# One tile loop over five engines for the edge sums' turn, the norm and the gate of a GNN and MoE kernel, and a slot table of single pass products

### What is the reference?

```python
xn = _layernorm(x)
x = x + _L0_gnn_ref(xn, ...) + _L0_mix_ref(xn[None], ...)[0]      # edge sums end here
x = x + _L0_ffn_ref(_layernorm(x)[None], gate_w, gate_b, ...)[0]  # norm, gate, 8 experts, top 2
...                                                               # a second layer of the same kind

# _L0_gnn_ref: per head, sum of weighted messages by destination, over the sum of weights
norm = exp_scores / (sum_exp[dst] + 1e-10)
outs = [segment_sum(messages * norm[:, hd:hd + 1], dst) for hd in range(H)]

# _L0_ffn_ref
probs = softmax(xf @ gate_w + gate_b)
top2_vals, top2_idx = top_k(probs, 2)
```

### What was edited?

The barrier between the turn stage and the gate goes, and the gate's weights are loaded a stage earlier. TensorE runs one loop of 30 steps: in step n it transposes the sums of tile n, then the normalised rows of tile n - 4 (`TURN_LAG = 4`), then makes the logits of tile n - 5. VectorE takes in step n the first reads of tile n + 1, the statistics of tile n - 2, and the division of tile n. GpSimd adds tile n to `z` and then makes the power -1/2 and the product for tile n - 3. ScalarE normalises tile n and copies tile n - 1 out of PSUM. The transposed rows get a tile of their own, `gth`. In the slot table the one-hots become fp32r (R32), the multiplication by the node's number moves to GpSimd, and the experts' bias products come behind the copy to `tabi`.

```diff
+TURN_LAG = 4
-    ohb = sb("ohb", [P, 2, GT, P], F32, s6m)
-    oha = sb("oha", [TP, 2, 2, GT, 2 * NUN], F32, s6m)
+    ohb = sb("ohb", [P, 2, 2, GT, P], R32, s6m)
+    oha = sb("oha", [TP, 2, 2, GT, 2 * NUN], R32, s6m)
...
@@ gpsimd
-        stage_end(pool, 4)
+        for n in range(NT + 3):
+            if n < NT:
+                pool.wait_ge(s["g_used"], n + 1)
+                nc.gpsimd.tensor_tensor(z[:, n, :], z[:, n, :], gout[:, n % 2, :], ALU.add).then_inc(s["z_add"], 1)
+            if n >= 3:
+                t = n - 3
+                pool.wait_ge(s["z_ve"], 2 * (t + 1))
+                me.link(pool, nc.gpsimd.tensor_tensor(rs6[:, 2, t:t + 1], rs6[:, 0, t:t + 1], mhalf[:, 0:1], ALU.pow))
+                me.join(pool)
+                nc.gpsimd.tensor_tensor(rs6[:, 3, t:t + 1], rs6[:, 1, t:t + 1], rs6[:, 2, t:t + 1], ALU.mult).then_inc(s["z_nr"], 1)
+        for g in range(NG):
+            hot_a = [TP, 2, GT, 2 * NUN]
+            pool.wait_ge(s["dve_go"], 9 + RR + g)
+            nc.gpsimd.tensor_tensor(oha[:, g % 2], oha[:, g % 2].bitcast(F32),
+                                    idf[:, g * GT:(g + 1) * GT].unsqueeze(1).unsqueeze(3).to_broadcast(hot_a), ALU.mult).then_inc(s["hot_w"], 1)
@@ tensor
-        for t in range(NT):
+        def turn_sums(t):
+
             if t >= 3:
                 pe.wait_ge(s["g_used"], t - 2)
             for k in range(MH + 1):
                 last = nc.tensor.transpose(pa[0:TP, t % 3, k * (MF + 1):(k + 1) * (MF + 1)],
                                            acc[:, k, t * TP:(t + 1) * TP], ident[0:MF + 1, 0:MF + 1])
             last.then_inc(s["g_ps"], 1)
-        stage_end(pe, 4)
...
-        turn_tile(0)
-        for n in range(NT):
-            if n + 1 < NT:
-                turn_tile(n + 1)
-            tile_logits(n)
+        for n in range(NT + TURN_LAG + 1):
+            if n < NT:
+                turn_sums(n)
+            if 0 <= n - TURN_LAG < NT:
+                turn_tile(n - TURN_LAG)
+            if n > TURN_LAG:
+                tile_logits(n - TURN_LAG - 1)
...
         for g in range(NG):
-            pe.wait_ge(s["dve_go"], 9 + RR + g)
+            pe.wait_ge(s["hot_w"], g + 1)
@@ scalar
+        for n in range(NT + 1):
+            if n < NT:
+                act.wait_ge(s["z_nr"], n + 1)
...
+                nc.scalar.activation(gate_rows(n // GT)[:, n % GT, :], z[:, n, :], ACT.Identity, bias=rs6[:, 3, n:n + 1],
+                                     scale=rs6[:, 2, n:n + 1]).then_inc(s["hn_ready"], 1)
+            if n:
+                act.wait_ge(s["t_ps"], GT + T_MOE + n)
...
+                nc.scalar.activation(hn_T(n - 1)[:, :, 0:TP], pt[:, (n - 1) % 2, 0:H * P].rearrange("p (h c) -> p h c", h=H)[:, :, 0:TP],
                                      ACT.Copy).then_inc(s["t_hi"], 1)
@@ vector
+        inverted = invert(0, sums(0))
+        for n in range(NT + 2):
+            if n + 1 < NT:
+                summed = sums(n + 1)
+            if n >= 2:
+                t = n - 2
+                dve.wait_ge(s["z_add"], t + 1)
+                me(nc.vector.bn_stats(st6[:, t % GT, :], zt(t)))
+                spread = me.value
+            if n < NT:
+                dve.wait_ge(me.sem, inverted)
+                nc.vector.tensor_tensor(gout[:, n % 2, :]..., by_feature(n)[:, 0:MH, 0:MF],
+                                        den[:, n % 2, 1, :]..., ALU.mult).then_inc(s["g_used"], 1)
+            if n + 1 < NT:
+                inverted = invert(n + 1, summed)
+            if n >= 2:
+                dve.wait_ge(me.sem, spread)
+                me(nc.vector.bn_aggr(mv6[:, t, :], st6[:, t % GT, :]))
+                me.join(dve)
+                nc.vector.tensor_scalar(rs6[:, 0, t:t + 1], mv6[:, t, 1:2], EPS, None, ALU.add).then_inc(s["z_ve"], 1)
+                nc.vector.tensor_scalar(rs6[:, 1, t:t + 1], mv6[:, t, 0:1], -1.0, None, ALU.mult).then_inc(s["z_ve"], 1)
+            if n >= GT + 6 and n % GT == 1:
+                gate_logits6(n // GT - 2)
...
-            nc.vector.tensor_tensor(oha[:, g % 2], oha[:, g % 2],
-                                    idf[:, tiles].unsqueeze(1).unsqueeze(3).to_broadcast(hot_a), ALU.mult).then_inc(s["dve_go"], 1)
```

More of the change, by code:

```diff
@@ L129 @@
 Q_MOE = NG
-Q_ROWS = Q_MOE + NG
+Q_ROWS = Q_MOE
 Q_L1 = Q_ROWS + NG
@@ L227, in build @@
     cx = sb("cx", [P, H, P], F32, s0)
+    s0.close()
+    s0 = ExitStack()
+    gth = sb("gth", [P, 2, H, P], F32, s0)
+    mv6 = sb("mv6", [TP, NT, 2], F32, s0)
+    rs6 = sb("rs6", [TP, 4, NT], F32, s0)
+    lg6 = sb("lg6", [TP, NT, NE], F32, s0)
+    gw6 = sb("gw6", [P, H, NE], F32, s0)
+    lgb6 = sb("lgb6", [TP, NE], F32, s0)
     s0.close()
@@ L372, in build @@
     wt8 = sb("wt8", [TP, NE], F32, s6m)
-    mv6 = sb("mv6", [TP, NT, 2], F32, s6m)
-    rs6 = sb("rs6", [TP, 3, NT], F32, s6m)
-    ohb = sb("ohb", [P, 2, GT, P], F32, s6m)
-    oha = sb("oha", [TP, 2, 2, GT, 2 * NUN], F32, s6m)
-    lg6 = sb("lg6", [TP, NT, NE], F32, s6m)
+    ohb = sb("ohb", [P, 2, 2, GT, P], R32, s6m)
+    oha = sb("oha", [TP, 2, 2, GT, 2 * NUN], R32, s6m)
     cc = sb("cc", [TP, NT, NE], F32, s6m)
-    gw6 = sb("gw6", [P, H, NE], F32, s6m)
-    lgb6 = sb("lgb6", [TP, NE], F32, s6m)
     s6m.close()
@@ L534, in build @@
               "msg_ld0 msg_ld1 msg_one oh_ready wm_ready ax_ready win_ps win_used "
-              "g_ps g_used out_st "
+              "g_ps g_used out_st z_add z_ve z_nr hot_w b1_go "
               "up_ps gf_done f_hi f_lo act_used "
@@ L612, in hn_T @@
     def hn_T(n):
-        return ohb[:, :, :, :].rearrange("p k j b -> p (k j b)")[:, n % 2 * 2 * P:(n % 2 + 1) * 2 * P].rearrange("p (h c) -> p h c", h=H)
+        return gth[:, n % 2]
     def hot_b(g):
-        return hn2[:, :, :].rearrange("p j d -> p (j d)").rearrange("p (k j b) -> p k j b", k=2, j=GT) if g % 2 else ohb
+        return ohb[:, g % 2]
     def gate_rows(g):
@@ L776, in _ @@
             sp.dma_start(to, of).then_inc(s["xin_ld"], 16)
+        sp.dma_start(gw6[:, :, :], a["L0_ffn_gate_w"].rearrange("(h p) e -> p h e", p=P)).then_inc(s["p6_ld"], 16)
+        sp.dma_start(lgb6[:, :], a["L0_ffn_gate_b"].rearrange("(o e) -> o e", o=1).to_broadcast([TP, NE])).then_inc(s["p6_ld"], 16)
         with sp.Fori(1, NCG // 2) as i:
@@ L789, in _ @@
         stage_end(sp, 3)
-        stage_end(sp, 4)
-        sp.dma_start(gw6[:, :, :], a["L0_ffn_gate_w"].rearrange("(h p) e -> p h e", p=P)).then_inc(s["p6_ld"], 16)
-        sp.dma_start(lgb6[:, :], a["L0_ffn_gate_b"].rearrange("(o e) -> o e", o=1).to_broadcast([TP, NE])).then_inc(s["p6_ld"], 16)
         for e in range(NE):
@@ L883, in _ @@
         sp.wait_ge(s["out_st"], 32 * NG)
-        stage_end(sp, 5)
+        stage_end(sp, 4)
     @block.gpsimd
@@ L1102, in _ @@
         head_roots(NTA, NT)
-        stage_end(pool, 5)
+        stage_end(pool, 4)
     @block.tensor
@@ L1855, in _ @@
             unit_d(end - 1, last_tile(end - 1))
-        stage_end(pe, 5)
+        stage_end(pe, 4)
     @block.scalar
@@ L2094, in _ @@
         stage_end(act, 3)
[L2095 to L2110, removed]
+        for n in range(NT + 1):
+            if n < NT:
+                act.wait_ge(s["z_nr"], n + 1)
+                if n >= 2 * GT:
+                    if n % GT == 0:
+                        act.wait_ge(s[f"row2_st{n // GT % 2}"], past[f"row2_st{n // GT % 2}"] + 32 * (n // GT // 2))
+                    act.wait_ge(s["t_ps"], T_MOE + n - GT + 1)
+                nc.scalar.activation(gate_rows(n // GT)[:, n % GT, :], z[:, n, :], ACT.Identity, bias=rs6[:, 3, n:n + 1],
+                                     scale=rs6[:, 2, n:n + 1]).then_inc(s["hn_ready"], 1)
+            if n:
+                act.wait_ge(s["t_ps"], GT + T_MOE + n)
+                if n >= 3:
+                    act.wait_ge(s["y_ps"], Y_MOE + n - 2)
+                nc.scalar.activation(hn_T(n - 1)[:, :, 0:TP], pt[:, (n - 1) % 2, 0:H * P].rearrange("p (h c) -> p h c", h=H)[:, :, 0:TP],
                                      ACT.Copy).then_inc(s["t_hi"], 1)
@@ L2115, in _ @@
         act.wait_ge(s["act_go"], ACT_GO + 1)
-        act.wait_ge(s["tab_go"], past["tab_go"] + 2)
+        act.wait_ge(s["b1_go"], 1)
         for u in range(NUN):
@@ L2258, in _ @@
                     split_upper(w + 1, part)
-        stage_end(act, 5)
+        stage_end(act, 4)
     @block.vector
@@ L2927, in invert @@
             return me.value
[L2929 to L2942, removed]
         def gate_softmax(n, tiles):
@@ L2967, in _ @@
         dve.wait_ge(s["p6_ld"], 32)
[L2969 to L2991, removed]
         def gate_logits6(g):
@@ L2997, in gate_logits6 @@
                                     lgb6[:, :].unsqueeze(1).to_broadcast([TP, GT, NE]), ALU.add).then_inc(s["y_used"], GT)
-        gate_stats(0)
+        inverted = invert(0, sums(0))
[9 more added lines that the diff above has]
+                dve.wait_ge(me.sem, inverted)
```

(25 more changed lines are left out.)

### Where does the old version spend its time?

How to read it: one execution, slowest core, us unless ns; L and a number is a source line. 1 busy time by engine, 2 the same in 40 slices (tenths; PEclk the granted TensorE clock), 3 DMA queues, 4 the chain that set the end, 5 groups by cost and what they waited for, 6 DMA issues and landing times. The chain is left out here.

```text
span 2854.1 us, 47883 instructions
## 1 busy us (share of the span) xinstructions
PE 2539.3 (89%) x16831; PEld 2356.5 (83%) x16831; DVE 1692.8 (59%) x4350; ACT 1328.8 (47%) x2855; POOL 1185.6 (42%) x1326
## 2 busy tenths in 40 slices
PE   6888999899989998988987999459799999899998
PEld 6778998899889988985667888348798899898898
DVE  4666877687768776655677132355556444544665
ACT  3334665466546654564521222222145454554687
POOL 1323553355335533557720322366654455554100
PEclk9989999999999999999975999757889899999899
DMA  4211112111211121233324545333321232333011
GB/s 108 70 35 38 44 46 61 38 45 45 60 38 45 45 61 28 57 86 85 84 58 120 155 143 145 105 110 88 90 82 31 75 99 85 90 102 94 12 46 30
DMA packets 137165, 205.25 MB, mean 72 GB/s; under 512 B 35133, under 2 KB 98429, under 8 KB 136802
## 3 DMA queue, kind: packets, MB, share of 16 engines
q0 software_dynamic: 37088, 94.23, 12.8%
q1 hardware_dynamic: 99842, 107.97, 12.7%
HBM read 168.50 MB, written 33.62 MB: 71 GB/s over the span
## 5 line engine op out<-in xcount | busy, mean ns | idle before, releaser
L924 POOL DMA_INDIRECT gat<-table,srcT x400 | 410.8, 1027 | 365.5 <-DVE m L2642 237.9
L1068 POOL DMA_INDIRECT x_rows<-table,srcT x392 | 383.5, 978 | 294.2 <-PE pg L1836 137.6
L588 PE MATMUL pa<-w,act 128*125 128x256 f32 x2400 | 358.9, 288 | 16.0 <-DVE act L2401 14.7
L588 PE MATMUL pb<-hT,w 128*128 128x378 f32 (+1 forms) x1920 | 337.0, 312 | 7.5 <-ACT gf L1907 6.1
L588 PEld LDWEIGHTS pa<-w,act 128*125 128x125 f32 x2400 | 314.1, 187 | 20.8 <-DVE act L2401 19.0
L2156 ACT ACTIVATE gf<-pb,bne 128x378 f32<-128x378 f32 (+1 forms) x320 | 193.9, 606 | 244.4 <-PE pb L588 141.9
L588 PEld LDWEIGHTS pb<-hT,w 128*128 128x128 f32 x1920 | 286.7, 189 | 11.6 <-ACT gf L1907 5.2
L1907 ACT ACTIVATE gf<-pb,b1s 128x378 f32<-128x378 f32 (+1 forms) x320 | 165.5, 517 | 115.2 <-PE pb L588 88.8
L2401 DVE TENSOR_TENSOR act<-gf,act 128x378 fp32r<-128x378 f32 (+1 forms) x320 | 154.1, 484 | 98.8 <-ACT act L1910 69.5
L588 PE MATMUL pb<-act,fw 128*128 128x378 f32 (+1 forms) x960 | 171.5, 330 | 27.0 <-ACT gf L2156 23.0
L3383 DVE TENSOR_TENSOR act<-gf,act 128x378 fp32r<-128x378 f32 (+1 forms) x180 | 87.6, 487 | 154.5 <-ACT act L2160 144.1
(11 more groups left out here) (492 smaller groups left out, 5709.8 us busy)
## 6 DMA issues: line engine op xcount, KB each, us to landing
e<-in_L_ffn_W_dram SPq DMA_DIRECT2D x40, 512.0 KB, 4.5
spill<-m SPq DMA_DIRECT2D x80, 170.0 KB
msg<-spill SPq DMA_DIRECT2D x40, 340.0 KB, 2.9
yslots<-yo SPq DMA_DIRECT2D x64, 128.0 KB
fraw<-in_L_ffn_W_dram SPq DMA_DIRECT2D x32, 256.0 KB
w1r<-in_L_mix_W_dram SPq DMA_DIRECT2D x7, 1024.0 KB, 4.9
gat<-table,srcT POOLq DMA_INDIRECT x400
x_rows<-table,srcT POOLq DMA_INDIRECT x392
```

The costliest lines, as they stand in the source:

```text
L588: mm = nc.tensor.matmul(ps, lhs(l), rhs(r), start=first and n == 0, stop=last and n == 2)
L924: pool.indirect_dma_start(out=gat[:, i % 2, c, :], out_offset=None, in_=table0, in_offset=bass.IndirectOffsetOnAxis(ap=srcT[:, i * GC + c: ...
L1068: pool.indirect_dma_start(out=x_rows[:, n % UB, c, :], out_offset=None, in_=table1, in_offset=bass.IndirectOffsetOnAxis(ap=srcT[:, at:at + ...
```

### How fast was the old version?

| what | value |
|---|---|
| median of 3 runs | 2846.92 us |
| the profiled execution's own time, and its span | 2855.82 us, 2854.1 us |
| PE, DVE, ACT, POOL busy in the span | 89%, 59%, 47%, 42% |
| granted TensorE clock, whole span | 0.925 |
| granted clock 1455 to 1465 / 1465 to 1470 / 1470 to 1570 (the stretches asked for) / 1575 to 1585 us | 1.00 / 0.56 / 0.50 / 1.00 |
| PE busy 1460 to 1495 / 1495 to 1520 / 1520 to 1540 us | 25.05 of 35 / 20.24 of 25 / 10.90 of 20 us |
| PE L1522, the two transposes of a tile in the gate | 16.2 us in 50 |
| DVE L2973 bn_stats, L2990 normalisation, each of 25 | mean 412 ns, 409 ns |
| POOL L1083, a product of 125x1 | mean 213 ns |
| POOL L1002, a product of 128x576 | mean 1153 ns |
| DVE wait for the gate's bias (DMA) behind the barrier | 4.1 us |
| DVE L3081, L3083, L3085, the three steps of a group's one-hots | mean 1.49, 0.82, 0.83 us |
| PE L1547, the slot table's products, 100 instructions, 1548.12 to 1569.7 us | 4.3 us a group |
| start of the copy to `tabi`, DVE L3096 | 1569.82 us |

### Did it help?

The kernel now needs 2.0% more time.

| | before | after |
|---|---|---|
| median of all runs | 2855.21 us (10 runs) | 2910.22 us (9 runs) |
| ratio of after to before | | 1.0203, 95% interval 1.0184 to 1.0222 |
| profiled execution: its time, its span | 2855.82, 2854.1 us | 2916.29, 2914.5 us |
| first sum transposes to last logits | 1462.33 to 1529.31 = 67.0 us | 1465.58 to 1594.22 = 128.6 us |
| last logits to the first one-hots | 15.7 us | 15.7 us |

The changed kernel is 2.0% slower: 55 us by the medians, 58 us by the ratio. The kernel before has a median of 2855.21 us over ten runs, where its first three gave 2846.92 us. The stretch between the first and the last row grew by 61.7 us, and the slot table behind it shrank by 3.8 us. The experts' stage is 3.2 us longer, and the rest shows 3.25 us more ahead of the stretch and 3.9 us less at the end.

A forecast was written before the change was run, and what follows sets the result against it. A four-engine ring was taken to bound the tile loop at 5.8 us a step, 132 us against 67; 2847 + 65 - 7 = 2905 us, shaded to 2903, range 2880 to 2920 us.

The forecast's parts named there:

- a ring of waits that spans one step: Tile loop over TensorE, VectorE, GpSimd and ScalarE: nothing overlaps between steps, so each costs the whole round, 5.8 us.
- The terms of the round: One step of the tile loop: each engine's instructions plus about 0.6 us for pipeline tails and handovers, 5.8 us in all.
- the row transposes: TensorE's transposes of a tile's normalised rows in each step: about 0.5 us at half clock.
- The handovers: Passing work between engines within a step, priced with pipeline tails: about 0.6 us.
- Filling and draining: Start and end of the tile loop: about 4 us to fill, 6 to drain, beside 21 steps taking 122 us.
- The forecast of no full clock in the stretch: Tile loop: TensorE is busy under half of each step, so no full clock was expected there.
- a hidden step of slack: Overlooked slack in the ring: TensorE's 2.2 to 2.4 us a tile sets the pace; faster by over 0.2%: chance 0.06.
- The most mis-sized term: Slot table behind the tile loop: about 3 us a group against 4.3 before, copy to the table 7 us earlier.

### Why was the prediction right, and the terms that were mis-sized?

**The main cause is a ring of waits that spans one step.** The prediction said that GpSimd makes tile t's scale only after adding tile t + 3, that this hangs on VectorE's reads of tile t + 4's sums, and that TensorE wants the scaled rows right behind those same transposes, so that a step costs the whole round. The trace of the changed kernel shows just this round: 5.72 us measured, 5.8 us forecast. The stretch grew from 67.0 to 128.6 us, by 61.7 us; 65 were forecast. In all 2903 us were forecast, 56 us over a median of 2846.92 us, and 2910.22 us measured, 55 us over the later median of 2855.21 us and 58 us by the ratio 1.0203. With the lag raised from four to six and nothing else altered, the stretch took 57.6 us and the kernel became faster than the one before (ratio 0.9958); with a lag of five it came level (1.0003); with GpSimd's power and product put ahead of its addition it was near level too (1.0022). These three runs leave the work of every engine as it is and alter only how many steps the round spans.

**The terms of the round.** TensorE was priced at 2.4 us and took 2.49, by errors that cancel: the sum transposes were priced at 1.0 and took 1.16, the row transposes 0.5 and 0.68, the logits 0.86 and 0.65. The row transposes were misread, as 50 of them in 16.2 us are 0.65 us a tile in the kernel before. VectorE was priced at 0.95 and took 0.90; GpSimd at 1.56 and took 1.44 on the chain (0.72 + 0.52 + 0.20). ScalarE was priced like its copy of the transposed rows, 0.38 us, but the normalisation with a scale and a bias for each row took 0.60. The handovers, priced at 0.6 with the pipeline's tails, took about 0.3. These misses cancel too: some 0.35 us too little for TensorE and ScalarE together, some 0.5 us too much for the rest. Filling and draining took 7.8 and 7.3 us where 4 and 6 were forecast, but there were 20 full rounds where 21 were counted.

**The clock.** The forecast of no full clock in the stretch came true: the granted clock is 0.50 in 1470 to 1580 us. It is not the cause of the loss: with a lag of six the clock was 0.50 as well, and a step cost 2.21 us, which is TensorE's own work at half clock.

**The other side.** The prediction gave a hidden step of slack as the strongest way to a faster kernel, with a stretch of 63 us and 2836 us in all. The slack was not there. Given by the lag of six it made 57.6 us and a median of 2841.39 us, so this was the right alternative to price, with a stretch 5 us too long and a total 5 us too low.

**Luck in the total.** In the two traces the stretch took 61.7 us more where 65 were forecast, the slot table 3.8 us less where 7 were, and the experts behind it 3.2 us more where nothing was. The first two misses cancel, so that the total agrees within 2 us (56 forecast, 58 by the ratio) is in part luck. In the time itself, 2903 us forecast and 2910 us measured, the miss of 7 us is no larger than what the start moved by: the later median of the kernel before is 8 us above the one that the forecast started from.

**The most mis-sized term is the slot table.** The prediction said about 3 us a group and 7 us earlier; it came 3.8 us earlier, 24.8 to 21.0 us. The instructions of TensorE did halve, 100 to 50. TensorE's products of the first, third and fifth group start at 1614.81, 1622.12 and 1628.35 us, which is 3.65 us a group and then 3.1. The chain of waits of the changed kernel from the first group's products on:

```profile
1614.81 2.36 PE pg L1566 x10
...
1617.19 1.50 DVE ohb L3076
...
1618.72 0.83 DVE oha L3079
...
1619.62 2.45 POOL oha L1042
...
1622.12 2.35 PE pg L1566 x10
...
1626.92 1.39 POOL oha L1042
...
1628.35 2.36 PE pg L1566 x10
```

This is a ring again. With two buffers the one-hots of a group wait for the products of the group two before, so the round of 7.31 us over TensorE, VectorE and GpSimd spans two groups. GpSimd's product takes 2.45 us in it, and 1.39 us in the next round, which at 6.23 us gives about the 3 us a group that was forecast. The product stands at 2.45 us once more ahead of the first group's products (it starts at 1612.32 us). At 1.39 us both times the table would have been 2.1 us shorter, which is two thirds of the 3.2 us missed. This is an estimate from these rows; it supposes that VectorE's instructions are not lengthened either, as its work before 1617.19 us had ended only 0.05 us earlier. The rest stays open, and no run took the collision away. Timeline of the changed kernel, first two groups:

```profile
1612.15 1.49 DVE L3076 TENSOR_TENSOR ohb<-iota,s 125x1280 fp32r<-125x1280 f32 x1
1612.32 2.44 POOL L1042 TENSOR_TENSOR oha<-oha,idf 125x640 fp32r<-125x640 f32 x1 [22.04 <-DVE oha L3079]
1613.67 1.76 DVE L3079 TENSOR_TENSOR oha<-iota,s 125x640 fp32r<-125x640 f32 x1
...
1615.52 1.38 POOL L1042 TENSOR_TENSOR oha<-oha,idf 125x640 fp32r<-125x640 f32 x1 [0.76 <-DVE oha L3079]
```

GpSimd's product takes 2.44 us when it meets VectorE's one-hots, and 1.26 to 1.38 us behind them. VectorE's 1280 elements, which had begun first, take their usual 1.49 us; its 640 elements, begun second, take 1.76 us against 0.82 us elsewhere. GpSimd's product ends at 1614.76 us and VectorE's at 1615.43 us, 0.67 us later: what overlaps here is not done side by side. The Trainium skill, "SBUF — State Buffer", section "Who interferes with whom", states that "A DVE instruction with two SBUF inputs contends with a GpSimd instruction that reads SBUF", and calls the shared pair of ports an exclusive lock. The trace agrees: both VectorE instructions read two tensors in SBUF, the one that began first was not lengthened (1.49 us), and the second ended 0.67 us after GpSimd's product.

**A part that the prediction left out.** Behind the table the experts wait longer for the upper clock. Stretches from the copy to `tabi` on (us, busy time of the engines, granted clock, DMA share, GB/s), first of the kernel before:

```profile
1569.80:1574.80 5.00, 5.00 (x24) 4.85 (x23) 0.22 (x1) 0.00 (x0) 2.90 (x3) 0.50 0.19 54
1574.80:1579.80 5.00, 3.77 (x20) 2.93 (x20) 1.38 (x2) 0.92 (x2) 3.78 (x4) 1.00 0.36 104
1579.80:1584.80 5.00, 5.00 (x26) 4.37 (x25) 0.69 (x1) 0.89 (x3) 1.96 (x3) 1.00 0.18 53
```

and of the changed kernel:

```profile
1630.90:1635.90 5.00, 4.41 (x24) 4.22 (x23) 4.28 (x9) 0.00 (x0) 3.35 (x3) 0.64 0.19 52
1635.90:1640.90 5.00, 2.66 (x9) 1.99 (x10) 0.69 (x1) 0.00 (x0) 2.88 (x4) 0.70 0.36 103
1640.90:1645.90 5.00, 5.00 (x18) 4.24 (x17) 0.69 (x1) 0.95 (x2) 1.89 (x2) 0.62 0.20 56
```

Before, the clock is at its upper level from the second stretch on. After, it is at 0.64, 0.70 and 0.62 in the three stretches, and TensorE runs 18 instructions in the third where it ran 26. The time from the copy to `tabi` to the last gelu is 244.4 us against 241.2 us, which takes back 3.2 of the 3.8 us. It goes with the clock of the second stretch. With a lag of five it was 244.2 us (clock 0.68 in that stretch), with GpSimd's power and product ahead of its addition 244.1 us (0.74), with a lag of six 241.5 us (1.00), and with the slot table alone put back 241.2 us (1.00). The lag of six has the new table, so the table doesn't decide this by itself; what does stays open. Each is one profiled execution.

### What carries over to other kernels?

In a loop over engines that run in order, write out which step of which engine each wait hangs on, follow the ring back to the engine that it began with, and divide the whole round by the number of steps it spans: here 5.7 us over one, two and three steps is 5.7, 2.9 and 1.9 us, and the step is that or the busiest engine's own work (2.2 us), whichever is longer. The slot table's two buffers follow the same rule, 7.31 us over two groups. A lookahead that one engine was given, here VectorE's reads of tile n + 1, and the order of two blocks within a step on another, eat steps of the lag that a constant seems to give. The swap of the two blocks shows the second of these; the first is read from the order of the code, and no run altered it. When each engine's largest wait is for its neighbour in a circle and none is busy for long, count the slack before blaming the slowest engine.

### What did the runs show of the hardware?

TensorE was busy for 20.00 of 20 us (1480 to 1500 us with the lag of six) and the granted clock stayed at 0.50, the 1.2 GHz level, all the while; the kernel before has the same in 1470 to 1475 and 1550 to 1570 us. Work in such a stretch has to be priced by rows at half clock: 2.21 us a tile here.

A power of one column of 125 rows cost GpSimd 0.55 us in the changed kernel, against 0.19 us for a product of the same size and 0.72 us for an addition of 256 columns.

VectorE and GpSimd lengthened each other's instructions with two SBUF inputs, VectorE's from 0.82 to 1.76 us and GpSimd's from 1.26 us, its shortest, to 2.44 us; the instruction that was running first kept its time (1.49 us). A VectorE `tensor_scalar` of 128x32, with one SBUF input, took 0.67 us beside GpSimd's second product and ended 0.03 us after it; with the slot table put back, where GpSimd has no product there, it took 0.18 us.
